# The place of VectorE's copy of the Haar result among the zero-fills of the tokenizer

**Profiler page.** The page is one execution under the profiler, slowest core; times in us unless marked ns, Lnnn a source line. Parts: engine busy times, 40 slices in busy tenths (PEclk is TensorE's granted clock), DMA queues, the critical chain, the costliest instruction groups (busy, mean ns, idle before and its releaser), DMA issues.

```text
span 220.4 us, 3769 instructions; the slowest of 8 cores (216.7 to 220.4 us)
## 1 busy us (share of the span) xinstructions
PE 183.8 (83%) x1283; PEld 144.9 (66%) x1283; DVE 138.6 (63%) x353; ACT 123.2 (56%) x341; POOL 103.1 (47%) x185
## 2 busy tenths in 40 slices
PE   0499199998676799999988699879979999999990
PEld 0499199883554577545976485434439988889980
DVE  0249945563489956445579969872687753447655
ACT  2185048767656467441499969971026576465611
POOL 5089921563889873800025544694599910000000
PEclk9999769999969679999999769997997999999996
DMA  5999980000000004065000000000000000000001
GB/s 122 256 249 255 262 353 7 3 1 1 3 0 0 0 10 136 0 207 224 1 4 0 0 0 3 0 1 3 1 0 4 0 0 0 0 3 0 0 0 50
DMA packets 3100, 11.91 MB, mean 54 GB/s; under 512 B 451, under 2 KB 1418, under 8 KB 2826
## 3 DMA queue, kind: packets, MB, share of 16 engines
q1 hardware_dynamic: 2496, 11.33, 17.3%
q10 hardware_dynamic: 586, 0.36, 0.7%
HBM read 11.41 MB, written 0.27 MB: 53 GB/s over the span
## 4 chain that ended last, share of the span: by engine, by line
PE 58%; DVE 25%; ACT 9%; issue 3%; DMA 3%; SPq 0%; DVEq 0%
PE PS L820 9%; PE PS L797 8%; PE PS L721 5%; PE PS L675 5%; PE PS L634 5%; PE PS L425 3%; DMA haar<-in_haar 3%; PE PS L737 3%; DVE key_parts L1245 3%; PE PS L395 2%; DVE key_parts L1125 2%; ACT probs L1013 2%; PE PS L496 2%; PE PS L432 2%; DVE mx L1261 2%
## 5 line engine op out<-in xcount | busy, mean ns | idle before, releaser
L1268 POOL TENSOR_TENSOR zfactor<-zfactor,half_power 128x2 f32<-128x2 f32 x18 | 13.2, 732 | 32.5 <-ACT turned L1038 32.3
L675 PE MATMUL PS<-early,probs 128*128 128x128 f32 (+1 forms) x108 | 20.7, 308 | 8.4 <-ACT probs L1013 3.6
L1328 DVE TENSOR_TENSOR qh<-hid,qa 128x370 fp32r<-128x370 f32 x24 | 14.4, 605 | 18.2 <-ACT hid L1091 14.6
L1088 ACT ACTIVATE qa<-PS,late 128x370 fp32r<-128x370 f32 x24 | 13.7, 571 | 20.4 <-PE PS L820 20.4
L675 PEld LDWEIGHTS PS<-early,probs 128*128 128x128 f32 (+1 forms) x108 | 13.7, 159 | 14.7 <-issue 11.7
L1261 DVE TENSOR_REDUCE mx<-PS 128x2 f32<-128x356 f32 x36 | 18.6, 522 | 5.8 <-PE PS L639 4.9
L634 PE MATMUL PS<-key_parts,qa 128*128 128x356 f32 x48 | 19.2, 444 | 3.2 <-DVE key_parts L1245 2.9
L797 PE MATMUL PS<-qa,key_parts 128*128 128x370 f32 x72 | 20.3, 336 | 0.1
L1023 DVE COPY turned<-PS 128x384 f32<-128x384 f32 (+1 forms) x27 | 14.4, 538 | 6.6 <-PE PS L675 6.5
L1013 ACT ACTIVATE probs<-PS,zbias,zfactor 128x178 f32<-128x178 f32 x36 | 16.8, 562 | 2.0 <-DVE zbias L1277 2.0
L1013 ACT ACTIVATE probs<-PS,mx 128x178 f32<-128x178 f32 x36 | 12.5, 412 | 8.8 <-DVE mx L1261 8.8
(11 more groups left out here) (241 smaller groups left out, 507.7 us busy)
## 6 DMA issues: line engine op xcount, KB each, us to landing
w<-in_w SPq DMA_DIRECT2D x1, 2304.0 KB, 10.9
w<-in_w SPq DMA_DIRECT2D x1, 1536.0 KB, 21.6
w<-in_w_rest SPq DMA_DIRECT2D x2, 768.0 KB, 13.6
w_qk<-in_w_qk SPq DMA_DIRECT2D x2, 576.0 KB, 16.3
rows<-in_rows SPq DMA_DIRECT2D x1, 768.0 KB, 17.0
w_pw<-in_w_pw SPq DMA_DIRECT2D x1, 720.0 KB, 16.3
pl_cols<-in_pl_cols SPq DMA_DIRECT2D x1, 576.0 KB, 9.8
pg_cols<-in_pg_cols SPq DMA_DIRECT2D x1, 576.0 KB, 12.0
```

Of the source, the lines that this page charges most:

```text
L675: ins = nc.tensor.transpose(PS[:, bank, 128 * c:128 * c + n], probs[0:n, u % PRING].rearrange("p j t -> p (j t)")[:, 128 * c:128 * c + 128 ...
L1088: nc.scalar.activation(hid_hi[u % 3], PS[:, H_BANKS[u % 3], 0:XN], ACT.Relu, bias=b1[:, u:u + 1])
L1328: nc.vector.tensor_tensor(hid_lo[u % 3], hid[u % 2][:], hid_hi[u % 3], ALU.subtract).then_inc(lo_ready, 1)
```

**Starting point.**

| | before |
|---|---|
| median of 3 runs | 221.59 us (221.39 to 222.62) |
| the profiled execution's own time | 222.16 us |
| its span on the slowest core | 220.4 us |
| spans of the 8 cores | 216.7 to 220.4 us |
| TensorE (PE) busy | 183.8 us, 83% |
| VectorE (DVE) busy | 138.6 us, 63% |
| ScalarE (ACT) busy | 123.2 us, 56% |
| GpSimd (POOL) busy | 103.1 us, 47% |

**Computes.**

```python
def forward(x, ...):
    loc = conv(x, pl_w, pl_b, stride=PATCH)
    loc = dwconv(gelu(loc), pl_dw, pl_pw, pl_pwb)
    g = wavelet_packet(x)                 # four levels of the Haar transform
    g = gelu(conv(g, pg_w1, pg_b1))
    g = gelu(dwconv(g, pg_dw, pg_pw, pg_pwb))
    glob = conv(g, pg_w2, pg_b2)
    ...
h = tokenizer(x, ...)
h = concatenate([h, txt], axis=1)
h = h + attention(layernorm(h), ...)
h = h + ffn(layernorm(h), ...)
```

**Change tried.** The wait for the second half of the Haar result and VectorE's copy of it move from ahead of the zero-fills to behind them. Nothing else changes.

```diff
             dve_scaled(dve, 0, lambda i: h0[:, i, :], lambda i: xn[:, i, :], range(BC), xn_ready)
 
 
-            dve.wait_ge(haar_psum, 2)
-            nc.vector.tensor_copy(xh[:, 3:6, :], PS[:, 1, 0:3 * NPOS].rearrange("p (k c) -> p k c", k=3)).then_inc(xh_ready, 1)
             dve.wait_ge(poolc, 1)
             for t in (qa, qh):
                 for g in range(GROUPS):
@@ -1124,6 +1122,8 @@
             for o in range(0, HEADS * T2, ZERO_RUN):
                 ins = nc.vector.tensor_copy(ka[:, o:o + ZERO_RUN], kf[:, 0:ZERO_RUN])
             ins.then_inc(keys_zeroed, 1)
+            dve.wait_ge(haar_psum, 2)
+            nc.vector.tensor_copy(xh[:, 3:6, :], PS[:, 1, 0:3 * NPOS].rearrange("p (k c) -> p k c", k=3)).then_inc(xh_ready, 1)
             dve.wait_ge(ld_chan, 16)
```

**Effect.** Change in run time: -3.4%.

| | before | after |
|---|---|---|
| median | 221.49 us (221.04 to 222.62, 4 runs) | 214.39 us (212.81 to 215.28, 4 runs) |
| profiled execution, its own time and span | 222.16, 220.4 us | 215.28, 213.5 us |
| spans of the 8 cores | 216.7 to 220.4 us | 206.8 to 213.5 us |
| start of the image turn (L530), mean of 8 cores | 55.6 us | 48.4 us |
| from there to the end, mean of 8 cores | 162.1 us | 161.7 us |

The ratio is 0.966, with a 95% interval of 0.960 to 0.971: 7.1 us less. The last two rows come from the traces of all cores: the whole gain is made before TensorE turns the first image tokens, and the 162 us behind that point are as long as before. Of the 7.3 us by which the image turn starts earlier, 0.6 us are not the change's: the first Haar matmul, which waits for the transfer of its matrix, started at 6.96 us in place of 7.54 us (mean of 8 cores), which leaves 6.7 us.

A forecast was written before the change was run, and what follows sets the result against it. VectorE was taken to bound the tokenizer stage. An earlier first pointwise product (1.1 us) plus a held clock (5.1 to 2.9 us) gains 3.3 us, a fallen clock 1.3 us; the middle, 2.4 us, gives 219.2 us, range 217.0 to 221.5 us.

The forecast's parts named there:

- VectorE's fills set the end of this stage: Tokenizer stage: VectorE idles from 11.32 to 14.15 us, then fills zeros for 8.40 us, while TensorE waits until 27.22 us.
- the fills keep their 8.40 us in the new place: VectorE, tokenizer: fills run from 11.35 to 19.8 us, copy ends about 20.2 us, depthwise work starts 2.8 us earlier.
- The price on TensorE: Tokenizer: projection of the Haar result waits from 16.86 until 20.2 us, a new idle gap of about 3.2 us.
- the 2.4 us forecast for the change: Whole kernel: the middle taken between gains of 3.3 us if the clock holds and 1.3 us if it falls.
- the 1.3 us counted for a fallen clock: Tokenizer: gain if TensorE's clock falls in the new gap, stretching about 3 us of work by some 2 us.
- The clock: TensorE, 27.2 to 32.3 us: if full clock holds, 5.1 us shrink to about 2.9 us; with 1.1 us, gain 3.3 us.
- what follows shifts as one chain: After the tokenizer stage: the rest is one chain and should shift with the stage's gain.

**Why the prediction missed: the size of the fills.**

**The main cause, as measured.** Before the change VectorE idled ahead of the Haar result, and the zero-fills moved into that time. There they met GpSimd before its stream of products had begun and took 3.4 us instead of 8.4 us. So they fitted in: the copy of the Haar result was still done before TensorE needed it, the first depthwise convolution started at 15.9 us instead of 22.9 us, and TensorE's 4.4 us of waiting and its fallen clock, 2.3 us, both vanished. Two kernels show that GpSimd's work is what makes the difference. With the fills in their new place, but made to begin beside GpSimd's products, they took 8.8 us and the kernel 220.12 us, against 222.18 us for the kernel before in the same series of runs; the change itself took 214.39 us against 221.49 us. With the fills in their old place and GpSimd's products held back until they were done, they took 3.4 us, and the kernel 218.9 us, as TensorE then waited for those products.

**That VectorE's fills set the end of this stage and could move into its idle time: right.** The chain of waits of the kernel after has no VectorE between the Haar matmuls and 28.5 us.

**The step that failed: that the fills keep their 8.40 us in the new place and end near 19.8 us.** They took 3.4 us and ended at 13.96 us. The duration was read from rows in which GpSimd was working all the time; the new place was ahead of that work. The rows of the kernel before already had the hint: a fill of 712 columns took 0.83 to 1.03 us there, twelve fills lasted as long as twelve or thirteen of GpSimd's products (13.5 us for twenty), and the small fills of 78 columns took 0.5 us each, which their size does not explain. In the new place a large fill came every 0.44 us and a small one every 0.11 us.

The Trainium skill has the rule behind it (SBUF — State Buffer, "Who interferes with whom"): VectorE and GpSimd share one pair of ports to SBUF, a copy or cast in a 2-port mode takes the pair for the whole instruction, and the other engine "fully blocks". The traces agree that the two hold each other up: the fills took 3.4 us where GpSimd was held back, 8.4 and 8.8 us where it was not. The page also says that the order of issue decides who blocks, which is what the change altered. In one point the measurement differs: the loser of the pair did not wait for one instruction only, as GpSimd's cast waited for a whole series of fills (2.41 us in place of 0.29 us).

**The price on TensorE, a new idle gap of 3.2 us: it did not come,** for it hung on the same term. As a mechanism it was right: when the fills were slowed again, TensorE stood still for 4.79 us and its clock went down to 0.57 for the next 4 us, as the prediction had allowed for. That kernel gained 2.1 us, which is near the 2.4 us forecast for the change only by chance: its tokenizer stage gained nothing beyond an earlier first Haar matmul (0.4 us), in place of the 1.3 us counted for a fallen clock, and its fills began about 1.5 us later, against the Haar result, than the forecast had them.

**The clock, 5.1 us from the first pointwise product to the end of the second taps that shrink to about 2.9 us: right.** It was 2.7 us, and filling TensorE's gap with unused matmuls, with nothing moved, brought the image turn 2.3 us forward (2.0 us from the first Haar matmul).

**That what follows shifts as one chain: right.** The mean stretch from the image turn to the end was 162.1 us before and 161.7 us after.

**What to carry to other kernels.**

A duration read from a trace belongs to its neighbours as well: before moving a VectorE copy, cast or fill, look at what GpSimd does at the old place and at the new one, and compare the length with the same instruction elsewhere or with its size. Work without inputs to wait for (zero-fills, constants) can go into the first idle time of its engine, ahead of the first wait, if it ends before the work that it delays is due: with fills of 8.8 us in the same place TensorE stood still for 4.79 us. When TensorE waits some microseconds for another engine, count the matmuls after the wait too: here the fallen clock cost 2.3 us on top of 4.4 us of waiting.

**What the runs showed that was not expected.**

The two engines did not always take turns. Where GpSimd's products were already running, VectorE's fills and GpSimd's products alternated about one to one: the large fills came every 0.89 us instead of every 0.44 us, and the twenty products took 13.5 us, against 12.05 us in the kernel after. Where a series of fills was under way, GpSimd waited for the end of the series, not for that of one fill: its cast of the identity took 2.41 us instead of 0.29 us and ended at 14.10 us, 0.14 us after the last fill, and on seven of the eight cores this cast took between 1.88 and 2.95 us. On the eighth, core 6, the cast took 0.54 us between two small fills. The first product then began at 11.16 us, 0.04 us ahead of the large fills but while the last small fill was still running (until 11.28 us), and the large fills ran at full speed:

```profile
10.40 0.42 DVE L1121 CAST qa<-rden 128x78 fp32r<-128x78 f32 x3
10.57 0.54 POOL L1541 CAST ident_bf<-early 128x128 bf16<-128x128 f32 x1 [6.83 <-DMA chan<-in_chan]
10.73 0.55 DVE L1121 CAST qh<-rden 128x78 fp32r<-128x78 f32 x3
11.16 9.39 POOL L1546 TENSOR_TENSOR diag<-early,chan 96x288 f32<-96x288 f32 x11
11.20 2.72 DVE L1123 CAST key_parts<-rden 128x712 fp32r<-128x712 f32 x6
```

Taken alone, that first product lasted 3.27 us and ended at 14.43 us, 0.52 us after the last fill, so it too waited out the series that was under way. Which engine was at work first does not settle it either: in the kernel whose products were held back until the fills were done, a product took 1.82 us beside a series of VectorE's depthwise steps that began 0.03 us after it. What decides when the engines alternate and when one waits out the other's series, no run here shows. The change is robust to it, since all eight cores had the six large fills done in 2.72 or 2.73 us.
